# A graph attention kernel on one core: the running maximum without a copy, and one linear product moved

## The edit

`maximum` no longer copies the stored row to `old_max`, and no longer updates the stored row. The new function `falls`, called once for each pair, takes the difference from the stored row itself and then updates that row. `new_max` is counted four times a group. The order on VectorE is changed with it: the addition of the first pair's aggregate stands ahead of the second pair's maximum, and the second pair's rescaling ahead of its difference. On TensorE the next group's `linear` stands between the third and fourth `masked`.

```diff
--- before.py
+++ after.py
@@ -888,6 +888,8 @@
         def tab_rows(o):
             return tab[:, o, :].rearrange("p (j w) -> p j w", w=G1.row)
 
+        NEW_MAX = 2 * PAIR
+
         def sync_gnn_loop(sp):
             g, s = G1, sig[G1]
 
@@ -976,7 +978,7 @@
             def edge_max(t):
 
                 o = t.slot
-                wait(pe, s.new_max, t.g + 1)
+                wait(pe, s.new_max, t.g * NEW_MAX + (NEW_MAX - 1))
                 for j in range(GROUP):
                     c = slice(j * HEADS, (j + 1) * HEADS)
                     p = slice(j // 2 * HEADS, (j // 2 + 1) * HEADS)
@@ -1002,9 +1004,9 @@
                 if left >= 2:
                     transposes(t.near(2))
                 masked(t, 2)
-                masked(t, 3)
                 if left >= 1:
                     linear(t.near(1))
+                masked(t, 3)
                 if not start:
                     aggregate(t.near(-1), 0)
                 if left >= 2:
@@ -1067,7 +1069,7 @@
                     last.then_inc(s.pay, 1)
 
             def rescales(t):
-                wait(act, s.new_max, t.g + 1)
+                wait(act, s.new_max, (t.g + 1) * NEW_MAX)
                 nc.scalar.activation(rescale[:, t.slot, 0:PAIR * HEADS], fall[:, t.slot, 0:PAIR * HEADS],
                                      ACT.Exp).then_inc(s.rescale, 1)
 
@@ -1184,16 +1186,21 @@
                 a = rows_of(regs, p)
                 nc.vector.tensor_tensor(a, a, AGG[p][:, 0:g.acc], ALU.add).then_inc(s.agg_read, 1)
 
+            def max_of(regs, p):
+                return max1[:, bass.ds(regs[2 * p], 1), :].rearrange("p a n -> p (a n)")
+
             def maximum(t, regs, p):
 
-                m = max1[:, bass.ds(regs[2 * p], 1), :].rearrange("p a n -> p (a n)")
-                nc.vector.tensor_scalar(old_max[:, p, :], m, 1.0, None, ALU.mult)
-                nc.vector.tensor_tensor(new_max[:, t.slot, p * HEADS:(p + 1) * HEADS], m, pair_max[:, p, :], ALU.max)
-                n.add(nc.vector.tensor_tensor(m, m, pair_max[:, p, :], ALU.max))
-
-            def falls(t):
-                nc.vector.tensor_tensor(fall[:, t.slot, 0:PAIR * HEADS], old_max[:, 0:PAIR, :].rearrange("p j h -> p (j h)"),
-                                        new_max[:, t.slot, 0:PAIR * HEADS], ALU.subtract).then_inc(s.new_max, 1)
+                nc.vector.tensor_tensor(new_max[:, t.slot, p * HEADS:(p + 1) * HEADS], max_of(regs, p),
+                                        pair_max[:, p, :], ALU.max).then_inc(s.new_max, 1)
+
+            def falls(t, regs, p):
+
+                c = slice(p * HEADS, (p + 1) * HEADS)
+                wait(v, s.new_max, t.g * NEW_MAX + 2 * p + 1)
+                nc.vector.tensor_tensor(fall[:, t.slot, c], max_of(regs, p), new_max[:, t.slot, c],
+                                        ALU.subtract).then_inc(s.new_max, 1)
+                n.add(nc.vector.tensor_tensor(max_of(regs, p), max_of(regs, p), pair_max[:, p, :], ALU.max))
 
             PER, SCORE_LINKS, ACC_LINKS = 13, 8, 2
 
@@ -1226,14 +1233,14 @@
                 maximum(t, regs, 0)
                 if left >= 1:
                     weigh(u, 0)
+                falls(t, regs, 0)
+                if not start:
+                    add_new(b, before_regs, 0)
                 n.wait()
                 maximum(t, regs, 1)
                 if not start:
-                    add_new(b, before_regs, 0)
-                n.wait()
-                falls(t)
-                if not start:
                     scale_old(b, before_regs, 1)
+                falls(t, regs, 1)
                 if left >= 1:
                     weigh(u, 1)
                     total(u)
```

## The computation

```python
s = x_l[src] + x_r[dst] + e_feat
s = jax.nn.leaky_relu(s, NEG_SLOPE)
alpha = jnp.einsum('ehc,hc->eh', s, att)
amax = jax.ops.segment_max(alpha, dst, num_segments=n)
ex = jnp.exp(alpha - amax[dst])
denom = jax.ops.segment_sum(ex, dst, num_segments=n)
alpha = ex / (denom[dst] + 1e-16)
out = jax.ops.segment_sum(alpha[..., None] * x_l[src], dst, num_segments=n)
```

## The kernel as it stood

| | before |
|---|---|
| median of three runs | 12083.16 us |
| the profiled execution's own time | 12083.36 us |
| its span in the trace | 12081.7 us |
| VectorE (DVE) busy | 8883.6 us, 74% |
| TensorE (PE) busy | 8347.7 us, 69% |
| GpSimd (POOL) busy | 5757.1 us, 48% |
| ScalarE (ACT) busy | 3988.0 us, 33% |
| mean granted TensorE clock | 0.84 |

### One profiled run, no edit

The page is one execution under the profiler, slowest core; times in us unless marked ns, Lnnn a source line. Parts: engine busy times, 40 slices in busy tenths (PEclk is TensorE's granted clock), DMA queues, the critical chain, the costliest instruction groups (busy, mean ns, idle before and its releaser), DMA issues. The chain is left out here.

```text
span 12081.7 us, 195117 instructions
## 1 busy us (share of the span) xinstructions
PE 8347.7 (69%) x47889; PEld 6504.4 (54%) x47889; DVE 8883.6 (74%) x27680; ACT 3988.0 (33%) x12972; POOL 5757.1 (48%) x6036
## 2 busy tenths in 40 slices
PE   0000057708999989899898999788777777776654
PEld 0000023306777777777777777677666666665542
DVE  7788777718888888888888888555455555557777
ACT  0000001105555555555555555444333333321100
POOL 0377777775777777776333333000033333334432
PEclk9999976659999999999999999899877777775555
DMA  2011123312222222222222223222311111110026
GB/s 76 5 13 12 13 53 74 76 24 73 76 77 77 78 76 76 78 77 77 76 77 78 76 76 78 73 73 73 64 19 18 18 18 19 18 17 8 8 33 229
DMA packets 952191, 681.62 MB, mean 56 GB/s; under 512 B 554650, under 2 KB 876947, under 8 KB 951120
## 3 DMA queue, kind: packets, MB, share of 16 engines
q0 software_dynamic: 210816, 281.76, 10.9%
q1 hardware_dynamic: 617542, 274.81, 8.8%
q10 hardware_dynamic: 123274, 120.20, 3.0%
HBM read 524.16 MB, written 152.05 MB: 56 GB/s over the span
## 5 line engine op out<-in xcount | busy, mean ns | idle before, releaser
L916 POOL DMA_INDIRECT wide<-xl_table,rec x1756 | 1705.8, 971 | 1763.5 <-PE bank L992 1196.4
L1730 POOL DMA_INDIRECT wide<-gate_table,rec x1220 | 1151.6, 944 | 1906.6 <-PE bank L1786 1243.9
L572 POOL DMA_INDIRECT records<-staged_rec,staged_slot x1563 | 1670.8, 1069 | 504.7 <-issue 462.5
L1065 ACT ACTIVATE wide<-wide,weight 128x65 f32<-128x65 f32 x7024 | 1782.0, 339 | 14.2
L640 POOL DMA_INDIRECT records<-staged_rec,staged_slot x1024 | 1046.0, 1021 | 333.2 <-issue 305.2
L946 PE MATMUL bank<-wide 128*128 128x256 f32 x3512 | 1182.1, 419 | 2.0 <-ACT attrT L1040 0.9
L1167 DVE TENSOR_REDUCE tmax<-bank 128x4 f32<-128x512 f32 x1756 | 1093.8, 682 | 9.5 <-PE bank L972 3.3
L500 PE MATMUL bank<-arena,ones 128*128 128x98 f32 x4 | 1.5, 470 | 1572.7 <-DVE arena L427 1572.7
L948 PE MATMUL bank<-we_store,attrT 76*128 76x256 f32 x3512 | 1070.3, 386 | 0.0
L992 PE MATMUL bank<-wide 128*128 128x277 f32 x3512 | 1057.1, 425 | 2.2 <-ACT wide L1065 2.2
L1766 PE MATMUL bank<-scoreT,select 92*128 92x128 bf16 x4880 | 572.6, 276 | 538.1 <-DVE scoreT L1930 435.2
(11 more groups left out here) (305 smaller groups left out, 18322.0 us busy)
## 6 DMA issues: line engine op xcount, KB each, us to landing
wide<-xr_table SPq DMA_DIRECT2D x878, 128.0 KB
y_table<-wide ACTq DMA_DIRECT2D x196, 256.0 KB
arena<-y_table SPq DMA_DIRECT2D x49, 1024.0 KB, 8.3
records<-staged_rec,staged_slot POOLq DMA_INDIRECT x2587
wide<-xl_table,rec POOLq DMA_INDIRECT x1756
wide<-gate_table,rec POOLq DMA_INDIRECT x1220, 2.4
records<-wide SPq DMA_DIRECT2D x4, 4170.5 KB, 25.9
rec<-records SPq DMA_DIRECT2D x439, 38.0 KB, 2.8
```

The lines of the kernel that those rows point to most:

```text
L572: nc.gpsimd.indirect_dma_start(out=out_rows, out_offset=bass.IndirectOffsetOnAxis(ap=staged_slot[0:r, o, j:j + 1], axis=0), in_=staged_rec ...
L916: nc.gpsimd.indirect_dma_start(out=tab[:, o, j * g.row:j * g.row + g.width], out_offset=None, in_=xl_table, in_offset=bass.IndirectOffsetO ...
L1065: last = nc.scalar.activation(row, row, ACT.Copy, scale=weight[:, j * HEADS + h:j * HEADS + h + 1])
L1730: nc.gpsimd.indirect_dma_start(out=tab2[:, o, j * g.width:(j + 1) * g.width], out_offset=None, in_=gate_table, in_offset=bass.IndirectOffs ...
```

## Measured

The kernel now needs 1.1% less time.

| | before | after |
|---|---|---|
| median | 12082.14 us (4 runs) | 11950.35 us (4 runs, 11943.66 to 11952.81) |
| the profiled execution's own time, its span | 12083.36, 12081.7 us | 11948.26, 11946.5 us |
| ratio of after to before | | 0.989, 95% interval 0.9873 to 0.9907 |
| first loop, its first to its last `shifted` on VectorE | 4846.4 us | 4683.7 us |
| from there to the end of the kernel | 4485.0 us | 4512.8 us |

The kernel became 132 us faster. The loop alone gained 163 us, and 28 us were lost again behind it, where no line was changed. (In the last two rows the ends are starts of single instructions in the trace. The fall of the mean granted clock from 0.84 to 0.787 is that of the first 2800 us, where TensorE is a quarter busy; other runs of the kernel before had a mean of 0.785 and took as long. The loop begins at 2750.3 us before and at 2749.9 us after.)

A forecast was written before the change was run, and what follows sets the result against it. VectorE was taken to bound the first loop: 0.15 - 0.075 + 0.15 = 0.225 us a group over 439 groups, about 99 us, less perhaps 10 us on TensorE, so 90 us off: 11,993 us, range 11,940 to 12,065 us.

The forecast's parts named there:

- TensorE's earlier start on the edge maximum: First loop, TensorE: claimed to be worth nothing, as TensorE is busy with the aggregate then.
- VectorE sets the pace of the first loop: First loop: VectorE's masked reductions waited only 6.2 us, and TensorE, nearly as full, waits for VectorE.
- The wait ahead of the second maximum: First loop, VectorE: 0.15 us idle a group, expected to be hidden by the first pair's subtraction and aggregate addition.
- A slower end: First loop, VectorE: register-addressed subtractions and updates each wait 0.15 us, adding 0.375 us a group, about 12,248 us; slower 0.11.
- The removed copies: First loop, VectorE: two copies gone save 0.15 us a group; the single subtraction becoming two adds 0.075 us.
- what comes off VectorE's queue comes off each of the 439 groups: First loop: saving of 0.225 us a group, hidden wait included, times 439 groups, about 99 us.
- The linear product between the masked products: First loop, TensorE: takes about 0.35 us where 0.20 us was idle; costs perhaps 10 us, at most 66 us.
- The hidden wait less the linear product: First loop: 0.15 us a group of VectorE wait hidden, less some 10 us on TensorE; 56 us together.
- the copies less the second subtraction: First loop, VectorE: 0.15 us a group saved less 0.075 us a group added; 33 us together.

## Review

### Why the prediction was right in its time and only in part in its reasons

The change took the kernel from 12,082 to 11,950 us; 11,993 us were predicted, with a range of 11,940 to 12,065 us. The main cause of the gain is the new order of the instructions, not the work that was removed. With the two copies kept and only the order changed (VectorE's operations and TensorE's linear product), the kernel took 11,980 us, which is 102 of the 132 us. The rest came from the removed instructions in a way that was not forecast: VectorE's loop body is 16 instructions a turn shorter, and with 16 idle instructions a turn put back the changed kernel took 11,976 us. What the copies cost as work is the difference between these two kernels, 4 us, which is inside the spread of their runs; TensorE's earlier start on the edge maximum, forecast at nothing, is in these 4 us too.

A turn is one pass through the loop's body, which is written out for eight groups; the six groups that do not touch the branch back are called plain here. Point by point:

- *VectorE sets the pace of the first loop.* Right for the kernel before. With the addition of the aggregate put back behind the second maximum, so that VectorE waits for its own results again, the changed kernel took 12,060 us, 109 us more. In the changed kernel VectorE waits for ScalarE in six of the eight groups of a turn.
- *The wait ahead of the second maximum, 0.15 us a group, will be hidden behind other work.* Right. VectorE's idle time ahead of the maxima fell from 124.8 to 61.6 us between 3000 and 7780 us of the span, which is 0.15 us a group.
- *A slower end, if each subtraction and each update of the stored row has to wait 0.15 us anew because a register addresses the row.* This did not come: VectorE was idle for 0.07 us ahead of all of them together.
- *The removed copies give 0.15 us a group, less 0.075 us for the second subtraction, and what comes off VectorE's queue comes off each of the 439 groups.* This step failed. A plain group became 0.20 us shorter with the copies gone (61.23 us for six, before 62.43 us), and 0.23 us shorter with the copies kept in the new order (61.07 us). In the new order the small operations of the second maximum stand between the addition and a rescaling that starts 0.65 us behind it at the earliest, and the second multiplication (`weigh` of the second pair) then waits for ScalarE, whose `size` ends 6.19 us (median) behind the group's `shifted` in every kernel. VectorE's own stretch from the first rescaling to that multiplication shrank from 2.86 to 2.55 us (medians) in the first groups of a turn, where ScalarE was ready; in the plain groups it shrank from 2.85 to 2.64 us, and in five of these six VectorE started 0.03 us behind ScalarE's end.
- *The linear product between the masked products costs some 10 us.* Wrong in sign. The fourth masked product came 0.60 us behind the third, as before. Putting the linear product back cost 31 us (11,981 us), all in the first group after the branch, where TensorE was busy for 9.2 to 9.7 of some 10 us. Alone, without VectorE's part, moving it gave nothing (12,083 us).
- *Left out: the branch back.* Every eight groups VectorE paused 3.59 us after its branch, while two blocks of instructions were loaded; the sum treated all 439 groups alike. With the body cut from 447 to 431 instructions one block is loaded and the pause is 3.02 us. TensorE, idle in that pause, then ran at 1.2 GHz for 212 us of the 53 turns instead of 355 us. The two groups at the turn gained about 72 us beyond what a plain group gained. With 16 idle instructions a turn put back the loop took 54 us longer, so these hang on the code's length and place; the rest of the gain at the turn came with the order (the two groups together, with copies kept: 25.97 us, before 26.35 us) and with the linear product.
- *Left out: what follows the loop.* The shorter code moved all later code of VectorE, and the time behind the loop grew from 4485 to 4513 us. The four kernels with the old length (before, the linear product alone, the order with the copies kept, the 16 idle instructions put back) needed 4482 to 4486 us there, the three with the shorter code 4506 to 4513 us.

So the range held in part by luck. The hidden wait less the linear product was forecast at 56 us, and the order gave 102 us; the copies less the second subtraction were forecast at 33 us and gave 4 us; the code's length was left out and gave 26 us (by the traces 54 us in the loop less 27 us behind it). The misses cancel in part, and the sum was 43 us short.

Not settled: how the gain of the order divides between VectorE's queue and TensorE's linear product, since the latter's worth depends on the rest (0 us alone, 31 us in the changed kernel); and why the pause is 3.31 us with those 16 idle instructions put back but 3.59 us before. That the lower clock lengthens the first group of a turn is read from the traces: in the changed kernel this group took 10.2 us in the five turns without 1.2 GHz, 10.94 us in the 35 turns with 3.4 us of it and about 11.8 us in those with 6.8 us or more. VectorE's idle time ahead of it was longer in the last of these too (about 3.6 us, against 3.2 us in the 35), and the clock was not varied by itself.

### What to carry to other kernels

An operation taken from the busiest engine is worth its time only where that engine does not wait right behind it; look for the next wait before the saving is multiplied by the number of groups. Where an engine waits for its own result, independent work moved in between hides the wait, and can be worth more than removing work. In a loop whose body is long, price the turn by itself: count the instructions of the engine that pauses there, and what the other engines do when they come out of the pause.

### What the runs showed of the hardware

- From the end of VectorE's branch back to its next instruction passed 2.94 to 3.62 us in seven kernels whose bodies have 431 or 447 instructions, on TensorE 0.06 us. Two blocks of 8 KB landed in every pause of the kernel before (3.59 us), one in every pause of the changed one (3.02 us). The Trainium skill ("Runtime: NRT & Kernel Launch", Instruction fetch mechanics) gives most engines an instruction memory of 512 instructions and TensorE one of 2048; the short pause of TensorE's body, which leaves 1,077 to 1,085 records a turn with weight loads and matmuls counted apart, agrees with that, and VectorE's body of 431, under 512, pauses nevertheless.
- Sixteen instructions more or less in one loop's body, and one in each group written out around it, moved the time of the code behind it, 4485 us, by 27 us, though no line of that code was changed.
- Where VectorE waited for its own result, about 0.03 us passed from the end of that operation to the next where the next has a fixed address, and 0.15 us ahead of the maxima, where the trace has an instruction of register arithmetic of 57 to 64 ns behind the wait. The subtraction and the update of the same row, which have none in the trace, stood idle for 0.07 us in the whole loop.
